# Keeping x in SBUF between the triangle product and the last stage, with a row gather inside SBUF

## The edit

The copies of x out of PSUM go to a buffer in SBUF, 64 pairs of 384 columns on 112 partitions (96 KB on each), which overlays a: the pairs are written in the order in which the channels of a are used up, and a lies behind a head of `X_HEAD` columns. In the first stage this head holds buffers of that stage. The stores of x to memory are gone, and so is the scratch tensor. In x a partition holds a row i of one channel of each pair; rows lie in the order of `x_place`, so that rows that follow one another are four partitions apart. The third stage gathers x for four rows by 16 DMAs from SBUF to SBUF: for each row, each channel parity and each half of the pairs, one partition's 32 pieces of 1536 bytes go to 32 partitions. z, the gate and the result move in blocks of two rows instead of four, the sum before the last layer norm has six blocks of two rows instead of three of four, and stores are issued six blocks behind the loads instead of two.

```diff
-CR = 4
+PAIRS = D // PAIR
+X_HEAD = PAIRS * L - D * LB * ROWS_OWN
+CR = 2
 CT = CR * LB
 CRING = 3
+SUM_RING = 6
+X_ROWS = 4
+X_RING = 2
+X_PIECES = 2
+STORE_LAG = 6
+X_STEP = 4
...
+def x_place(n):
+    return n % (ROWS_OWN // X_STEP) * X_STEP + n // (ROWS_OWN // X_STEP)
...
+        x_all = sb("x_over_a", [P, PAIRS * L])
+        x_head = x_all[:, 0:X_HEAD]
+        at = x_all[:, X_HEAD:].rearrange("p (d n i) -> p d n i", d=D, n=LB)
...
-            at = shorter.enter_context(nc.sbuf_tensor("a_turned", [P, LB, D, ROWS_OWN], F32))
...
-                    dve.tensor_tensor(at[:, u % LB, :, u // LB], own_bank(u)[:, 0:D], own_gates[h % OWN_SLOTS][:, u % GT, 0:D],
+                    dve.tensor_tensor(at[:, :, u % LB, x_place(u // LB)], own_bank(u)[:, 0:D], own_gates[h % OWN_SLOTS][:, u % GT, 0:D],
...
-        x_out = [sb(f"x_out{k}", [PAIR_P, L]) for k in range(out_ring)]
+        x_out = [x_all[0:PAIR_P, m * L:(m + 1) * L] for m in range(PAIRS)]
...
-            def store(m):
-                sp.wait_ge(x_copied, m + 1)
-                for e in range(PAIR):
-                    sp.dma_start(x_view[PAIR * m + e], x_out[m % out_ring][e * HALF_P:e * HALF_P + R])\
-                        .then_inc(x_stored[m % out_ring], 16)
             for d in range(B_EARLY):
                 sp.dma_start(b_raw[d][EARLY_P:], b_view[d, EARLY_P:]).then_inc(b_loaded[d], 16)
-            for d in range(B_EARLY, B_RING):
+            for d in range(B_EARLY, D):
                 load_b(d)
-            for m in range(pairs):
-                for d in range(PAIR * m, PAIR * (m + 1)):
-                    if d + B_RING < D:
-                        load_b(d + B_RING)
-                if m >= HELD_BACK:
-                    store(m - HELD_BACK)
-            for m in range(pairs - HELD_BACK, pairs):
-                store(m)
-            for k in range(out_ring):
-                sp.wait_ge(x_stored[k], 16 * PAIR * len(range(k, pairs, out_ring)))
...
             def copy(m):
                 act.wait_ge(x_multiplied, PAIR * (m + 1))
-                wait(act, x_stored[m % out_ring], (m // out_ring) * 16 * PAIR)
-                act.activation(x_out[m % out_ring][:], ps_x[m % x_ring][0:PAIR_P, 0:L], ACT.Identity).then_inc(x_copied, 1)
+                act.activation(x_out[m], ps_x[m % x_ring][0:PAIR_P, 0:L], ACT.Identity)
                 wait(act, squares_summed, m - 1)
...
-                        last = pe.matmul(ps_x[m % x_ring][e * HALF_P:e * HALF_P + R, 0:L], at[:, n, d],
+                        last = pe.matmul(ps_x[m % x_ring][e * HALF_P:e * HALF_P + R, 0:L], at[:, d, n],
...
         gate0 = sbs("fgate0_", [P, CT, D], CRING)
-        xt = sbs("fxt", [D, CR * L], CRING)
-        s_sum = sbs("s_sum", [P, CT, D], CRING)
+        xt = sbs("fxt", [D, X_ROWS, L], X_RING)
+        s_sum = sbs("s_sum", [P, CT, D], SUM_RING)
...
+            def load_x(c):
+                wait(sp, q_ready, (c - X_RING + 1) * X_ROWS)
+                x_rows = x_all.rearrange("p (h m k) -> p h m k", h=X_PIECES, k=L)
+                for h in range(X_PIECES):
+                    for n in range(c * X_ROWS, (c + 1) * X_ROWS):
+                        for e in range(PAIR):
+                            at, to = e * HALF_P + x_place(n), h * D // X_PIECES + e
+                            sp.dma_start(xt[c % X_RING][to:to + D // X_PIECES - e:PAIR, n % X_ROWS], x_rows[at:at + 1, h])\
+                                .then_inc(x_loaded[c % X_RING], 16)
             def load(c):
                 k, left = c % CRING, (c - CRING + 1) * CR
-                wait(sp, q_ready, left)
-                sp.dma_start(xt[k][:], x_dram[:, c * CR * L:(c + 1) * CR * L]).then_inc(x_loaded[k], 16)
                 wait(sp, y_part_ready, left)
-                sp.dma_start(gate0[k][:], gate0_view[c]).then_inc(gate0_loaded[k], 16)
+                sp.dma_start(gate0[k][:], gate0_view[:, c * CT:(c + 1) * CT]).then_inc(gate0_loaded[k], 16)
                 wait(sp, y_ready, left)
                 sp.dma_start(z[k][:], z_view[c]).then_inc(z_loaded[k], 16)
@@ -1002,13 +1013,20 @@
                 sp.dma_start(out_view[n // CR][:, tiles(n)], result[slot(n)][:, tiles(n)])\
                     .then_inc(stored[slot(n)], 16)
+            load_x(0)
             for c in range(CRING):
                 load(c)
-            for c in range(chunks + 2):
+                if c + 1 < X_RING:
+                    load_x(c + 1)
+            for c in range(chunks + STORE_LAG):
                 if c + CRING < chunks:
                     load(c + CRING)
-                if 0 <= c - 2 < chunks - 1:
-                    store(c - 2)
+                if (c + 1) % (X_ROWS // CR) == 0:
+                    n = (c + 1) // (X_ROWS // CR) - 1 + X_RING
+                    if n < ROWS_OWN // X_ROWS:
+                        load_x(n)
+                if 0 <= c - STORE_LAG < chunks - 1:
+                    store(c - STORE_LAG)
...
-                if n % CR == 0:
-                    pe.wait_ge(x_loaded[slot(n)], loads(n))
+                c = n // X_ROWS
+                pe.wait_ge(x_loaded[c % X_RING], (c // X_RING + 1) * X_PIECES * X_ROWS * PAIR * 16)
                 wait(pe, proj_ready, n - 1)
                 for t in range(LB):
-                    at = (n % CR) * L + t * P
-                    last = pe.matmul(ps_q[n % 2][:, t * D:(t + 1) * D], xt[slot(n)][:, at:at + P],
+                    last = pe.matmul(ps_q[n % 2][:, t * D:(t + 1) * D], xt[c % X_RING][:, n % X_ROWS, t * P:(t + 1) * P],
                                      const["Wo"][:], start=True, stop=True)
...
-                        const["rstd"][:, n * LB + t:n * LB + t + 1], const["bo"][:], ALU.mult, ALU.add)
+                        const["rstd"][:, x_place(n) * LB + t:x_place(n) * LB + t + 1], const["bo"][:], ALU.mult, ALU.add)
...
-                    wait(dve, normal_ready, n - (CRING - 1) * CR)
+                    wait(dve, normal_ready, n - (SUM_RING - 1) * CR)
```

More of the change, by code:

```diff
@@ L112, in scratch @@
         return nc.dram_tensor(name, (D, size + PAD), F32, kind="Internal").ap()[:, 0:size]
-    b_dram, x_dram = scratch("b_scratch", TOKENS), scratch("x_scratch", TOKENS_OWN)
-    gate0_dram = nc.dram_tensor("gate0_scratch", z_rows.shape, F32, kind="Internal").ap()
+    b_dram = scratch("b_scratch", TOKENS)
+    gate0_dram = nc.dram_tensor("gate0_scratch", (P, TOKENS_OWN // P, D), F32, kind="Internal").ap()
     with ExitStack() as ctx:
@@ L126, in bass_pair_layers @@
         }
-        for n, outputs in (("own", OWN), ("own_b", OF_B), ("b", OF_B)):
-            const[n + "_high"] = sb(n + "_high", [D, len(outputs) * D], F32R)
-            const[n + "_low"] = sb(n + "_low", [D, len(outputs) * D], F32R)
         for n in ("Wo", "Wle"):
@@ L149, in bass_pair_layers @@
         x_sum = raw["weights"][0:PAIR_P, 0:L // D].rearrange("p a b -> p (a b)")
-        square_sum = sb("square_sum", [PAIR_P, L])
+        square_sum = raw["weights"][0:PAIR_P, L // D:2 * L // D].rearrange("p a b -> p (a b)")
+        x_all = sb("x_over_a", [P, PAIRS * L])
+        x_head = x_all[:, 0:X_HEAD]
+        at = x_all[:, X_HEAD:].rearrange("p (d n i) -> p d n i", d=D, n=LB)
         with ExitStack() as shorter:
-            at = shorter.enter_context(nc.sbuf_tensor("a_turned", [P, LB, D, ROWS_OWN], F32))
+            for n, outputs in (("own", OWN), ("own_b", OF_B), ("b", OF_B)):
+                for part in ("_high", "_low"):
+                    const[n + part] = shorter.enter_context(nc.sbuf_tensor(n + part, [D, len(outputs) * D], F32R))
             incoming = shorter.enter_context(nc.sbuf_tensor("incoming", [P, LOAD_RING * LOAD_G * GT * D], F32))
@@ L156, in bass_pair_layers @@
             project(nc, z_all, b_dram, gate0_dram, {"weights": weights, "columns": columns, "rows": rows},
-                    raw, const, at, incoming, b_loaded)
-            triangle(nc, at, incoming, b_loaded, b_dram, x_dram, x_sum, square_sum)
-        finish(nc, z_rows, gate0_dram, x_dram, x_sum, square_sum, out, const)
+                    raw, const, at, x_head, incoming, b_loaded)
+            triangle(nc, at, x_all, incoming, b_loaded, b_dram, x_sum, square_sum)
+        finish(nc, z_rows, gate0_dram, x_all, x_sum, square_sum, out, const)
 OWN, OF_B = ("Wa", "Wga", "Wgo"), ("Wb", "Wgb")
@@ L166, with project @@
 ROWS_SIZE = sum(copies for _, copies in ROWS) * D
-def project(nc, z_all, b_dram, gate0_dram, given, raw, const, at, incoming, b_loaded):
+def project(nc, z_all, b_dram, gate0_dram, given, raw, const, at, x_head, incoming, b_loaded):
     batch = BATCH_G * GROUP
@@ L200, in project @@
         rstd = [sb(f"rstd{k}", [P, tiles]) for k in range(STATS_RING)]
-        zn = [sb(f"zn{k}", [P, GT, D]) for k in range(zn_ring)]
+        places = (x_head[:, k * GROUP:(k + 1) * GROUP] for k in range(X_HEAD // GROUP))
+        zn = [next(places).rearrange("p (t d) -> p t d", d=D) for _ in range(zn_ring)]
         zt_high = [sb(f"zt_high{k}", [D, GROUP], F32R) for k in range(zt_ring)]
```

(28 more changed lines are left out.)

## The program it belongs to

```python
z_n = layernorm(z)                                    # over the 128 channels
a = linear(z_n, Wa, ba) * sigmoid(linear(z_n, Wga, bga))
b = linear(z_n, Wb, bb) * sigmoid(linear(z_n, Wgb, bgb))
x = einsum('bijd,bjkd->bikd', a, b)                   # one 384x384 product for each channel d
y = z + linear(layernorm(x), Wo, bo) * sigmoid(linear(z_n, Wgo, bgo))

left = y @ W_left + b_left + (y @ W_eq + b_eq)
gate = sigmoid(y @ W_gate + b_gate)
right_sum = sum(y @ W_right + b_right, axis=2)        # over the row
out = (left * right_sum * gate) @ W_out + b_out
result = layer_norm(out + y)
```

## Where the time went without the edit

| | us |
|---|---|
| time, median of 3 (lowest to highest) | 1101.88 (1101.33 to 1102.65) |
| the profiled execution's own time | 1103.9 |
| its span on the slowest core, core 7 | 1102.0 |
| spans of all cores | 1088.2 to 1102.0 |
| PE busy | 945.8 (86%) |
| ACT / DVE / POOL busy | 758.4 / 744.3 / 724.8 |

### Its profile

How to read it: one execution, slowest core, us unless ns; L and a number is a source line. 1 busy time by engine, 2 the same in 40 slices (tenths; PEclk the granted TensorE clock), 3 DMA queues, 4 the chain that set the end, 5 groups by cost and what they waited for, 6 DMA issues and landing times. The chain is left out here.

```text
span 1102.0 us, 18675 instructions; the slowest of 8 cores (1088.2 to 1102.0 us)
## 1 busy us (share of the span) xinstructions
PE 945.8 (86%) x5114; PEld 714.6 (65%) x5114; DVE 744.3 (68%) x1995; ACT 758.4 (69%) x1651; POOL 724.8 (66%) x774
## 2 busy tenths in 40 slices
PE   3999999999999999999999957565665656999993
PEld 1899998888888888888888822222222225888882
DVE  6887788999999999999999511111111114799997
ACT  1688789999999999999999912112121221488886
POOL 2877756888898888888898822222222234688885
PEclk8999999999999999999999977889888886999997
DMA  9577778999999999899997879999999988637743
GB/s 278 142 198 194 214 198 223 266 297 261 305 302 289 264 302 286 287 293 299 279 284 261 253 237 323 309 312 317 312 311 317 309 269 266 240 128 233 230 167 121
DMA packets 85141, 285.92 MB, mean 259 GB/s; under 512 B 9264, under 2 KB 34352, under 8 KB 75952
## 3 DMA queue, kind: packets, MB, share of 16 engines
q1 hardware_dynamic: 85040, 284.73, 84.2%
HBM read 180.88 MB, written 103.81 MB: 258 GB/s over the span
## 5 line engine op out<-in xcount | busy, mean ns | idle before, releaser
L622 POOL TENSOR_TENSOR gated_b<-linear,gate 128x512 f32<-128x512 f32 x192 | 248.3, 1293 | 95.6 <-ACT linear L565 65.4
L853 PE MATMUL ps_x<-incoming,a_turned 128*48 128x384 f32 x768 | 166.9, 579 | 104.7 <-DMA incoming<-b_scratch 104.6
L452 DVE TENSOR_TENSOR zt_low<-ps_zt,zt_high 128x512 fp32r<-128x512 f32 x288 | 197.9, 687 | 50.9 <-ACT zt_high L553 50.3
L425 DVE BATCH_NORM_STATS2 stats<-incoming 128x6 f32<-128x256 f32 x576 | 224.9, 425 | 3.3 <-DMA incoming<-z_all 3.3
L605 POOL TENSOR_TENSOR zn<-incoming,rstd 128x384 f32<-128x384 f32 x252 | 205.1, 828 | 0.0
L829 POOL TENSOR_TENSOR square_sum<-square_sum,x_square 112x384 f32<-112x384 f32 x64 | 63.8, 997 | 205.0 <-ACT x_square L819 204.7
L853 PEld LDWEIGHTS ps_x<-incoming,a_turned 128*48 128x48 f32 x768 | 60.4, 139 | 211.0 <-issue 201.4
L804 DVE TENSOR_TENSOR raw_weights<-ps_x,raw_weights 112x384 f32<-112x384 f32 x64 | 35.7, 557 | 230.8 <-ACT x_square L819 230.8
L559 ACT ACTIVATE gate<-ps_gate,bgb_col 128x512 f32<-128x512 f32 x267 | 185.5, 695 | 7.4 <-PE ps_gate L676 2.9
L817 ACT ACTIVATE x_out<-ps_x 112x384 f32<-112x384 f32 x64 | 31.5, 492 | 218.4 <-DMA x_scratch<-x_out 199.3
L668 PE MATMUL ps_zt<-identity,zn 128*128 128x128 f32 x1152 | 173.2, 273 | 8.9 <-POOL zn L616 8.9
(11 more groups left out here) (163 smaller groups left out, 1808.3 us busy)
## 6 DMA issues: line engine op xcount, KB each, us to landing
incoming<-z_all SPq DMA_DIRECT2D x144, 512.0 KB, 9.3
b_scratch<-gated_b SPq DMA_DIRECT2D x71, 1024.0 KB, 7.5
incoming<-b_scratch SPq DMA_DIRECT2D x122, 576.0 KB, 13.5
gate_scratch<-own_gates SPq DMA_DIRECT2D x36, 256.0 KB, 3.5
x_scratch<-x_out SPq DMA_DIRECT2D x128, 72.0 KB, 10.9
fxt<-x_scratch SPq DMA_DIRECT2D x12, 768.0 KB, 8.2
fgate<-gate_scratch SPq DMA_DIRECT2D x12, 768.0 KB, 9.5
fz<-z_rows SPq DMA_DIRECT2D x12, 768.0 KB, 10.6
```

Source lines behind the costliest of these rows:

```text
L425: dve.bn_stats(stats[s % STATS_RING][:, ((g % STATS_G) * GT + t) // 2, :], z_tiles(g)[:, t:t + 2].rearrange("p t c -> p c t")).then_inc(me ...
L452: dve.tensor_tensor(zt_low[g % zt_ring][:], ps_zt[g % turned_ring][:], zt_high[g % zt_ring][:].bitcast(F32), ALU.subtract).then_inc(low_do ...
L622: pool.tensor_tensor(to, linear[of_pool(g) % linear_slots][:], gate[g % gate_slots][:], ALU.mult)\
L853: last = pe.matmul(ps_x[m % x_ring][e * HALF_P:e * HALF_P + R, 0:L], at[:, n, d], b_raw[d % B_RING][:, n * L:(n + 1) * L], start=n == 0, s ...
```

## Measured

The edit hardly moved the run time (+0.32%).

The changed kernel takes 1103.7 us against 1101.2 us for the kernel before (medians of 20 runs each). Leaving out runs in which one half of the chip was disturbed, the ratio is 1.0032, with a 95% interval of 1.0023 to 1.0041: slower by 0.3%. The forecast was 1073 us.

A forecast was written before the change was run, and what follows sets the result against it. The DMA queue was taken to bound the stage forming x, TensorE the last stage. 1101.9 - 29.9 (stores of x) - 2 (drain) + 3 (late x, longer start) = 1073 us, range 1064 to 1092.

The forecast's parts named there:

- The stage that forms x was said to be bound by the DMA queue: Stage forming x: DMA engines full at 316 GB/s from 820 to 860 us, matmuls filling only 24.3 of 40 us.
- the stores of x to be on its path: Stage forming x: 128 stores of 72 KB leave the full queue; nearly all their time was expected on the path.
- The size, 29.9 us: Stage forming x: time saved by removing 9.44 MB of stores of x, at 316 GB/s.
- About 2 us for the end of the last stores: Before the last stage: the drain of the last stores goes too, saving about 2 us.
- That TensorE would stay the bound of the last stage: Last stage: TensorE busy 30.00 of 30 us, DMA share 0.75; four rows take about 12.5 us of matmuls.
- the 5 us left beside the other streams: Last stage, four rows: 12.5 us of matmuls, 7.5 us of queue for other streams, leaving 5 us for 0.79 MB.
- an allowance of 3 us: Last stage: 3 us added for late x and a longer start, 16 issues standing before the first gate and z.
- The forecast's way to a slower kernel: Last stage: single-partition reads only four abreast, 10 + 7.5 us against 12.5, adding 55 us, about 1127 us; slower 0.11.
- eight abreast and 157: Last stage: x read out of eight partitions at 157 GB/s, eight times one DMA engine's 19.6 GB/s, fitting without much to spare.

## Afterwards

### Why the prediction was wrong

The main cause of the measured outcome: the gather that brings x to the last stage takes 192 DMA issues of 48 KB instead of 12 of 768 KB, and the one queue that issues every DMA spends about 0.62 us on each. That is 10 us for four rows, with the other issues and short waits 16.6 us, where TensorE needs 12.5 us. With x drawn from many partitions, 192 issues took 1090.9 us and 96 issues of twice the size took 1062.7 us, on the same chip: 28 us hang on the number of issues. The second part is the source: each DMA reads one partition. With 192 issues, drawing the pieces from 32 partitions instead of one moved the ratio to the kernel before from 1.0032 to 0.9944, about 10 us. Together that is 38 us, about what the last stage of the slowest core lost (195.8 to 234.3 us). The two parts don't come off singly: 96 issues of twice the size that still read one partition each made the kernel slower, 1124.8 us against 1104.5 us of the kernel before on that chip. Seen from TensorE, the loss is 28 us more of waiting for x (3.5 to 31.5 us) and 9 us more for the same 1022 matmuls (164.4 to 173.4 us busy), at a granted clock of 0.88 instead of 0.91; it falls after such waits (0.61 in the 7 us after one of them).

- The stage that forms x was said to be bound by the DMA queue, and the stores of x to be on its path: right. It went from 262.0 to 221.1 us.
- The size, 29.9 us, was too small by 11 us on the slowest core. It took the removed 9.44 MB at the rate before. But the transfers that stay ran faster as well: 333 GB/s against 314 from 650 to 860 us. The 122 loads of a whole channel of b (72.0 MB) are 229 us at 314 and 216 us at 333, 13 us less. On cores 0 to 3, the other half of the chip, where the rate before was 321 to 324 GB/s, the stage became 31.8 to 34.0 us shorter, close to the forecast. That the small stores had slowed the loads is the plain reading, but no run separates it.
- About 2 us for the end of the last stores: right in size. From the last matmul to the first load of the last stage it was 5.2 us before (906.2 to 911.4) and 2.8 us after (867.6 to 870.4).
- That TensorE would stay the bound of the last stage is the step that failed. The sum priced the gather by what the DMA engines can move in the 5 us left beside the other streams, and counted the 16 issues only as a later start, within an allowance of 3 us. The cost was 38.5 us: four rows took the issuing queue 16.6 us and TensorE 12.5 us. The time of an issue was never multiplied by their number. The trace of the kernel before has the issues of x in its last stage (min, median and longest in ns):

```profile
L987 SPq DMA_DIRECT2D fxt<-x_scratch x12: 319/429/1775, 911.4 to 1046.6; - x12
```

Sixteen at the median of 0.43 us are an estimated 6.9 us, and six others 2.6 us. That would have made 9.5 us of the 12.5, tight but no bound. An issue of the gather took 0.62 us instead, which makes 10 us, and the others 4.1 us.

- The forecast's way to a slower kernel was reads from single partitions that run only four abreast and need 10 us for four rows; it gave about 1127 us (its terms add up to 1125, or to 1128 with the allowance of 3 us). Such a limit exists: eight DMAs of 96 KB, each from one partition, took 10.35 us of the queue, 76 GB/s where the forecast had eight abreast and 157. They landed in 5.8 us and were issued every 1.29 us, by which an estimated four to five were in flight. With whole rows this limit binds, at 1124.8 us; that this is near the 1127 us is in part luck, as the issues of the other streams took their share too. In the changed kernel, with half rows, both limits ask for 10 us per block, and taking the source limit away gave back only 10 us.
- The Trainium skill, SBUF — State Buffer, section "Door 1: The DMA port swizzle", says that a DMA's bandwidth depends on how many of 16 SBUF ports its partitions reach, and gives 27.2 GB/s for one port. By that page 96 KB out of one partition are an estimated 3.6 us. The traces agree in kind: 96 KB landed in 5.8 us from one partition and in 3.5 us from 64. No run here tells a port from a partition.
- The Trainium skill, Trainium Kernel Development and Optimization, section "Key Constraints", says of the queues that several issuing engines run on the same 16 DMA engines, so that issuing from more than one "only saves the sequencer's issue time". In this last stage that time is the bound. Moving z, gate and result to another queue wasn't tried.

With whole rows gathered from many partitions the kernel took 1062.7 us (ratio to the kernel before 0.9681), and with plain copies in place of the gather 1066.6 us (0.9656). Both bring the wrong data and are no kernels to use, but they show that the rest of the change is worth 3.2 to 3.4%, more than the 2.6% of the forecast. Two things stay open. The floor of 0.6 us is measured as it stands, not taken apart, nor is it known why the large loads from memory were issued in 0.43 us. And how one source partition holds up SP is not shown, only that it does.

### What to carry to other kernels

Price a DMA stream three times: by bytes over the engines, by what its source and destination partitions can give, and by the number of issues times the time of one in the queue that issues them, together with all other issues of that queue. When a stream that came in few large DMAs is turned into many small ones, the third sum can decide, as it did here; compare it with the time that the bound engine needs for the same rows. If two sizes of a transfer take the same time in the queue, an issue floor is at work; if a larger one takes longer and fetching the same pieces from more partitions cures it, it is the source.

### What the runs showed of the hardware

- One issue from the SP queue took 0.62 us at 48 KB, 0.63 us at 24 KB and 0.6 to 0.7 us at 12 KB, with the DMA engines not full (shares of 0.3 to 0.8); 96 KB from 64 partitions took 0.62 us and 96 KB from a single one 1.29 us.
- A queue held up by a transfer shows in the issues behind it: the gate's issue after the gather took 1.31 us when a DMA read 96 KB from one partition, 0.57 us when it read them from 64.
- The DMA share can mislead: in the last stage it rose from 0.75 to 0.87 while the bytes per second fell by a fifth (242 to 190 GB/s), and gathers of sixteen issues, alone in the queue, gave a share of 0.75 at 69 GB/s when each DMA read one partition and 0.31 at 78 GB/s when it read 32. The plain reading is that engines held up by one partition count as busy.
- With the 1536-byte stores to memory among the loads of b the full DMA engines moved 314 GB/s, without them 333 GB/s (314 to 324 and 331 to 333 over all cores). That the stores are the cause is not separated.
- A wait of PE costs more than its own time: after 8 us in which PE was busy for 3.3 us, the next 7 us had a granted clock of 0.61, mostly the lower level of 1.2 GHz, and the 10 us after them 1.00. Over the last stage the granted clock was 0.88 instead of 0.91, and the same 1022 matmuls took 9 us more.
